# An eight-sublayer network in one launch: the expert router in two halves, one inside the head loop ahead of it, one between the token gathers

### What does this kernel compute?

```python
def _L1_attn_ref(x, W_q, W_k, W_v, W_o):       # linear attention, 16 heads of 64
    ...
    kv = jnp.einsum('bshd,bshe->bhde', k, v)
    attn = jnp.einsum('bshd,bhde->bshe', q, kv) * scale
    out = attn.reshape(B, S, H * Dk) @ W_o.T
    return out

def _moe_forward(hidden_states, gate_w, w1, w2, w3):    # 8 experts, best 2 of each token
    ...
    router_logits = x @ gate_w.T
    expert_weights = jax.nn.softmax(router_logits.astype(jnp.float32), axis=1)
    _, selected_experts = jax.lax.top_k(expert_weights, K)
    ...
    expert_mask = jax.nn.one_hot(top_k_idx, E, dtype=jnp.int32)
    mask_fused = expert_mask.reshape(b, s * K, E)
    count_fused = jnp.cumsum(mask_fused, axis=1)
    ...
    dispatch_mask = (combine_mask != 0).astype(dtype)
    dispatch = jnp.einsum('bsm,bsec->ebcm', hidden_states, dispatch_mask)
    h1 = jnp.einsum('ebcm,emh->ebch', dispatch, w1)
    h3 = jnp.einsum('ebcm,emh->ebch', dispatch, w3)
    expert_out = jnp.einsum('ebch,ehm->ebcm', jax.nn.silu(h1) * h3, w2)
    final = jnp.einsum('ebcm,bsec->bsm', expert_out, combine_mask)
    return final

def _L2_attn_ref(x, Win, bin_, A_log, B, C, Dp, dt, Wout, bout):
    ...
    powers = jnp.exp(logdA[:, :, None] * t)
    k = jnp.einsum('dn,dnl->dl', C * dB, powers)
    k_f = jnp.fft.rfft(k, n=n_fft)
...
x = _layernorm(x + _L1_attn_ref(x, L1_attn_W_q, L1_attn_W_k, L1_attn_W_v, L1_attn_W_o), axis=-1)
x = _layernorm(x + _L1_ffn_ref(x, L1_ffn_gate_w, L1_ffn_w1, L1_ffn_w2, L1_ffn_w3), axis=-1)
x = _layernorm(x + _L2_attn_ref(x, ...), axis=-1)
```

### What does the change do?

- Layer norm 2, the transposes and the router's logits of chunks 0 and 1 move into the loop over the batches; VectorE takes their statistics between kernel terms 28 and 45.
- The router's choice, counts and positions are done for tiles 0 to 7 (first half) and 8 to 15 (second half) apart. The first choice stands right behind the kernel terms, ahead of the statistics of chunks 2 and 3. The second stands between dispatch masks 5 and 6.
- The spectrum of the third layer's kernel goes ahead of the first gather (it stood between the first and the second); the second counts go ahead of the fourth gather.
- ScalarE alone copies the gathered tokens out of PSUM, both banks in one instruction; before, VectorE copied one of the two.
- The unread products (`keep_clock`) between these steps are fewer.

```diff
--- before.py
+++ after.py
@@ -418,6 +417,18 @@
+        HT = NT // 2
+
+        def logits_bank(half):
+            return 2 * half
+
+        def counts_bank(half):
+            return 2 * half + 1
+
+        def comb_bank(t):
+
+            return 0 if t <= HT // 2 else 2 * (t % 2)
+
         def out3_bank(c):
             return 0 if c < 2 else c
...
@@ -862,40 +873,61 @@
+            def router_exp(half):
+                act.wait_ge(s_lsub, half + 1)
+                t = slice(HT * half, HT * (half + 1))
+                a.activation(r_pr[:, t, :], r_lg[:, t, :], ACT.Exp).then_inc(s_lexp, 1)
+
             for b in range(BATCH):
                 if b + 1 < BATCH:
                     gram_keys_out(b + 1)
+                if b == 5:
+                    xT_out(3, 0)
+                if b == 7:
+                    xT_out(3, 1)
                 head_products_out(b)
                 if 1 <= b + 1 < NC:
                     kernel_exp(b + 1)
+                if b == 4:
+                    ln_apply(2, 0)
+                if b == 6:
+                    ln_apply(2, 1)
                 if b >= 2 and b % 2 == 0:
                     l1M_out(b // 2 - 1)
+            router_exp(0)
             l1M_out(NC - 1)
-            for c in range(NC):
-                ln_apply(2, c)
-                if c:
-                    xT_out(3, c - 1)
-            xT_out(3, NC - 1)
-
-            act.wait_ge(s_lsub, 1)
-            a.activation(r_pr, r_lg, ACT.Exp).then_inc(s_lexp, 1)
+            ln_apply(2, 2)
+            ln_apply(2, 3)
+            xT_out(3, 2)
+            xT_out(3, 3)
...
             def combT_out(t):
                 act.wait_ge(s_ctp, t + 1)
-                a.activation(combT[:, t, :], pair_of_banks(2 * (t % 2)), ACT.Copy).then_inc(s_cT, 1)
-
-            for b in range(BATCH):
-                act.wait_ge(s_xdp, 2 * b + 1)
-                a.activation(xd[:, 0:4, b, :], ps[:, 4 + 2 * (b % 2), 0:HALF_SLOTS].rearrange("p (e s) -> p e s", s=CAP),
+                a.activation(combT[:, t, :], pair_of_banks(comb_bank(t)), ACT.Copy).then_inc(s_cT, 1)
+
+            def tokens_out(b):
+                act.wait_ge(s_xdp, 2 * b + 2)
+                bank = 4 + 2 * (b % 2)
+                a.activation(xd[:, :, b, :].rearrange("p (k e) s -> p k e s", k=2),
+                             ps[:, bank:bank + 2, 0:HALF_SLOTS].rearrange("p k (e s) -> p k e s", s=CAP),
                              ACT.Copy).then_inc(s_xda, 1)
-                if b == 0:
-
-                    act.wait_ge(s_kfp, 1)
-                    a.activation(kf, ps[:, 6:8, :].rearrange("p k (m c) -> p (k m) c", c=P), ACT.Copy).then_inc(s_kf, 1)
-                if b:
-                    combT_out(2 * b - 2)
-                    combT_out(2 * b - 1)
+
+            tokens_out(0)
+            act.wait_ge(s_kfp, 1)
+            a.activation(kf, ps[:, 6:8, :].rearrange("p k (m c) -> p (k m) c", c=P), ACT.Copy).then_inc(s_kf, 1)
+            combT_out(0)
+            combT_out(1)
+            router_exp(1)
+            tokens_out(1)
+            combT_out(2)
+            combT_out(3)
+            tokens_out(2)
+            for b in range(3, BATCH):
+                tokens_out(b)
+                combT_out(2 * b - 2)
+                combT_out(2 * b - 1)
...
@@ -1249,45 +1281,50 @@
-            for q in range(NSTATE):
-                kernel_terms(q)
-
-            dve.wait_ge(s_kacc, 2 * NSTATE)
-            v.tensor_scalar(kT[:, 0, 0:1], kT[:, 0, 0:1], cols[:, 18:19], None, ALU.add).then_inc(s_kacc, 1)
-            layer_norm(2)
-            wide = lambda x: x.unsqueeze(2).broadcast_to([P, NT, EXPERTS])
-            dve.wait_ge(s_lg, 1)
-            lg = ps[:, 4, 0:NT * EXPERTS].rearrange("p (t e) -> p t e", e=EXPERTS)
-            link(v.tensor_reduce(r_mx, lg, AX.X, ALU.max))
-            v.tensor_tensor(r_lg, lg, wide(r_mx), ALU.subtract).then_inc(s_lsub, 1)
-            dve.wait_ge(s_lexp, 1)
-            link(v.tensor_reduce(r_sum, r_pr, AX.X, ALU.add))
-            link(v.reciprocal(r_rec, r_sum))
...
-            v.tensor_tensor(r_mask, r_oh, r_s, ALU.add).then_inc(s_mask, 1)
-
-            dve.wait_ge(s_mask, 1)
-            dve.wait_ge(s_cnt, 1)
-            v.tensor_tensor(pair(r_pos), ps[:, 5, 0:NT * EXPERTS].rearrange("p (two b e) -> p b two e", two=2, e=EXPERTS),
-                            pair(r_mask), ALU.mult).then_inc(s_pos, 1)
-
...
+            def router_max(half):
+                dve.wait_ge(s_lg, half + 1)
+                mx, lgs = half_of(half, r_mx, r_lg)
+                lg = ps[:, logits_bank(half), 0:HT * EXPERTS].rearrange("p (t e) -> p t e", e=EXPERTS)
+                link(v.tensor_reduce(mx, lg, AX.X, ALU.max))
+                v.tensor_tensor(lgs, lg, wide(mx), ALU.subtract).then_inc(s_lsub, 1)
+
+            def top_two(half):
+                mx, total, rec, tmax, pr, s, oh, p2, mask = half_of(
+                    half, r_mx, r_sum, r_rec, r_t, r_pr, r_s, r_oh, r_p2, r_mask)
+                dve.wait_ge(s_lexp, half + 1)
+                link(v.tensor_reduce(total, pr, AX.X, ALU.add))
+                link(v.reciprocal(rec, total))
+                link(v.tensor_tensor(pr, pr, wide(rec), ALU.mult))
...
+                link(v.tensor_tensor(s, s, wide(tmax), ALU.is_ge))
+                v.tensor_tensor(mask, oh, s, ALU.add).then_inc(s_mask, 1)
+
+            def positions(half):
+                mask, pos = half_of(half, r_mask, r_pos)
+                dve.wait_ge(s_mask, half + 1)
+                dve.wait_ge(s_cnt, half + 1)
+                counted = ps[:, counts_bank(half), 0:HT * EXPERTS].rearrange("p (two b e) -> p b two e", two=2, e=EXPERTS)
+                v.tensor_tensor(pair(pos), counted, pair(mask), ALU.mult).then_inc(s_pos, 1)
 
             def dispatch(t):
+                dve.wait_ge(s_pos, t // HT + 1)
                 if t >= 4:
...
-            dve.wait_ge(s_pos, 1)
-            for t in range(4):
-                dispatch(t)
-
+            for q in range(28):
+                kernel_terms(q)
+            ln_stats(2, 0)
+            for q in range(28, 45):
+                kernel_terms(q)
+            ln_stats(2, 1)
+            for q in range(45, NSTATE):
+                kernel_terms(q)
+            dve.wait_ge(s_kacc, 2 * NSTATE)
+            v.tensor_scalar(kT[:, 0, 0:1], kT[:, 0, 0:1], cols[:, 18:19], None, ALU.add).then_inc(s_kacc, 1)
+            router_max(0)
+            top_two(0)
+            ln_stats(2, 2)
             dve.wait_ge(s_kps, 1)
             v.tensor_copy(ktok, ps[:, 7, 0:2 * P].rearrange("p (i c) -> p i c", c=P)).then_inc(s_kt, 1)
-            for b in range(BATCH):
-                dve.wait_ge(s_xdp, 2 * b + 2)
-                v.tensor_copy(xd[:, 4:8, b, :], ps[:, 5 + 2 * (b % 2), 0:HALF_SLOTS].rearrange("p (e s) -> p e s", s=CAP)
-                              ).then_inc(s_xdv, 1)
-                if b + 2 < BATCH:
-                    dispatch(2 * b + 4)
-                    dispatch(2 * b + 5)
+            ln_stats(2, 3)
+            positions(0)
+            dispatch(0)
+            dispatch(1)
+            dve.wait_ge(s_rstd, rstd_at(2, NC - 1) + 1)
+            normalise(x_tok, mv, rstd, (NT - 2, NT - 1)).then_inc(s_xtok, 1)
+            for t in range(2, HT - 2):
+                dispatch(t)
+            router_max(1)
+            top_two(1)
+            for t in (HT - 2, HT - 1):
+                dispatch(t)
+            positions(1)
+            for t in range(HT, NT):
+                dispatch(t)
...
@@ -1743,21 +1797,12 @@
-            gram_keys(0)
-            for b in range(BATCH):
-                if b + 1 < BATCH:
-                    gram_keys(b + 1)
-                head_products(b)
-                if b >= 2 and b % 2 == 0:
-                    sum_heads(b // 2 - 1)
-            sum_heads(BATCH // GB - 1)
-            for c in range(NC):
+            def heads_out(c):
                 pe.wait_ge(s_ms, c + 1)
                 for i in range(CT):
                     t = CT * c + i
                     mm = te.matmul(ps[:, c, P * i:P * (i + 1)], xTt(t), l1M[:, t // 2, :], start=True, stop=True)
                 mm.then_inc(s_out, 1)
-            keep_clock(2)
...
@@ -1770,47 +1815,57 @@
-
             def router(c):
                 pe.wait_ge(s_xT, 3 * NC + c + 1)
                 for t in range(CT * c, CT * (c + 1)):
-                    mm = te.matmul(ps[:, 4, EXPERTS * t:EXPERTS * (t + 1)], xTt(t), wT[:, GATE:GATE + EXPERTS],
+                    at = EXPERTS * (t % HT)
+                    mm = te.matmul(ps[:, logits_bank(c // 2), at:at + EXPERTS], xTt(t), wT[:, GATE:GATE + EXPERTS],
                                    start=True, stop=True)
-                if c == NC - 1:
+                if c % 2:
                     mm.then_inc(s_lg, 1)
 
-            pe.wait_ge(s_hs, BATCH * 2)
-            x_transpose(3, 0)
-            keep_clock(1)
-            x_transpose(3, 1)
-            keep_clock(1)
-            router(0)
-            x_transpose(3, 2)
```

(124 more changed lines are left out.)

### What does the profiler show before the change?

The page is one execution under the profiler, slowest core; times in us unless marked ns, Lnnn a source line. Parts: engine busy times, 40 slices in busy tenths (PEclk is TensorE's granted clock), DMA queues, the critical chain, the costliest instruction groups (busy, mean ns, idle before and its releaser), DMA issues.

```text
span 501.0 us, 7398 instructions
## 1 busy us (share of the span) xinstructions
PE 455.4 (91%) x2559; PEld 324.1 (65%) x2559; DVE 310.7 (62%) x834; ACT 214.1 (43%) x427; POOL 200.4 (40%) x236
## 2 busy tenths in 40 slices
PE   6788899899989799999999989989889989999893
PEld 4457578667766577666666659848556645667672
DVE  1597815289854785333333313579786989977785
ACT  1224642694434156333333332200574872463435
POOL 3497498100031589000000001277671325875523
PEclk9899999999999999999999999999999999999998
DMA  6930000400000000022222100000000000000002
GB/s 128 281 84 1 2 1 1 122 2 1 1 1 0 1 1 1 1 62 60 65 68 70 40 2 1 1 0 2 1 1 0 1 1 0 2 0 2 1 1 84
DMA packets 24813, 13.71 MB, mean 27 GB/s; under 512 B 7100, under 2 KB 24392, under 8 KB 24776
## 3 DMA queue, kind: packets, MB, share of 16 engines
q1 hardware_dynamic: 24776, 13.24, 9.9%
HBM read 12.18 MB, written 1.05 MB: 26 GB/s over the span
## 4 chain that ended last, share of the span: by engine, by line
PE 63%; DVE 16%; ACT 6%; POOL 6%; issue 5%; DMA 2%; SPq 1%; ACTq 0%; POOLq 0%; DVEq 0%
PE ps L1870 7%; PE ps L1840 5%; PE ps L1874 5%; PE ps L1899 4%; PE ps L1723 3%; DVE arena_b L1406 3%; PE ps L1684 3%; PE ps L1677 3%; PE ps L1741 3%; PE ps L1731 3%; PE ps L1817 2%; PE ps L1563 2%; DVE arena_a L1341 2%; PE ps L2064 2%; DMA bias_tok<-in_L_attn_bp 2%
## 5 line engine op out<-in xcount | busy, mean ns | idle before, releaser
L589 POOL TENSOR_SCALAR rstd<-mv 128x4 f32<-128x4 f32 x32 | 7.8, 242 | 196.7 <-DVE mv L1145 195.9
L1321 DVE TENSOR_TENSOR arena_a<-ps,arena_b 128x320 f32<-128x320 f32 (+1 forms) x64 | 31.4, 491 | 64.2 <-PE ps L1874 53.3
L917 ACT ACTIVATE arena_b<-ps 128x320 f32<-128x320 f32 (+1 forms) x64 | 27.9, 436 | 58.8 <-PE ps L1870 58.7
L1870 PE MATMUL ps<-arena_b,arena_a 128*128 128x320 f32 x128 | 46.2, 444 | 1.8 <-DVE arena_a L1321 1.0
L1140 DVE TENSOR_TENSOR x_tok<-ps,x_tok 128x512 f32<-128x512 f32 x20 | 13.6, 681 | 43.6 <-PE ps L1899 20.1
L592 POOL TENSOR_TENSOR rstd<-rstd,mhalf 128x4 f32<-128x4 f32 x32 | 34.5, 1080 | 2.7
L656 POOL TENSOR_TENSOR arena_a<-arena_a 128x640 f32<-128x640 f32 x16 | 27.4, 1747 | 17.3 <-DVE arena_a L1294 12.7
L1874 PE MATMUL ps<-arena_b,arena_a 128*128 128x320 f32 x96 | 33.7, 432 | 0.0
L1870 PEld LDWEIGHTS ps<-arena_b,arena_a 128*128 128x128 f32 x128 | 22.8, 189 | 16.5 <-issue 7.4
L1245 DVE SCALAR_TENSOR_TENSOR arena_a<-arena_a 128x128 f32<-128x128 f32 x126 | 33.2, 350 | 0.0
L1150 DVE TENSOR_SCALAR x_tok<-x_tok,mv,rstd 128x128 f32<-128x128 f32 x76 | 24.2, 381 | 10.2 <-POOL rstd L592 9.6
(11 more groups left out here) (290 smaller groups left out, 1073.5 us busy)
## 6 DMA issues: line engine op xcount, KB each, us to landing
arena_a<-in_L_ffn_w SPq DMA_DIRECT2D x16, 192.0 KB, 2.8
arena_a<-in_L_ffn_w SPq DMA_DIRECT2D x8, 224.0 KB, 2.4
x_tok<-in_L_attn_x SPq DMA_DIRECT2D x4, 256.0 KB, 6.8
arena_a<-in_L_ffn_w SPq DMA_DIRECT2D x32, 32.0 KB, 2.5
out<-x_tok SPq DMA_DIRECT2D x4, 256.0 KB, 2.3
arena_a<-in_L_ffn_w SPq DMA_DIRECT2D x2, 256.0 KB, 6.8
arena_a<-in_L_attn_W_q SPq DMA_DIRECT2D x1, 512.0 KB, 5.3
arena_a<-in_L_attn_W_k SPq DMA_DIRECT2D x1, 512.0 KB, 6.6
```

The costliest lines, as they stand in the source:

```text
L917: a.activation(esil[dst, n % 2, :], ps[src, 4 + n % 2, 0:HALF_SLOTS], ACT.Silu).then_inc(s_sil, 1)
L1321: v.tensor_tensor(eh[r, e % 2, j, HALF_SLOTS * hb:HALF_SLOTS * (hb + 1)], ps[r, (6 if full else 4) + m % 2, 0:HALF_SLOTS], esil[r, m % 2, ...
L1870: te.matmul(ps[:, 4 + n % 2, 0:HALF_SLOTS], ew13[e % 2][:, at:at + P], rhs, start=True, stop=True).then_inc(s_eh1, 1)
```

### How long did it take before?

| | before |
|---|---|
| time, median of 3 (lowest to highest) | 501.95 us (501.55 to 502.79) |
| the profiled execution: its own time, its span | 502.75 us, 501.0 us |
| mean granted TensorE clock | 0.993 |
| busy: PE, PEld, DVE, ACT, POOL | 455.4, 324.1, 310.7, 214.1, 200.4 us |
| chain that ended last: PE, DVE, ACT, POOL, issue | 63%, 16%, 6%, 6%, 5% |

### Faster or slower?

Faster: a run takes 2.3% less time than it did.

The changed kernel takes 490.48 us (median of 4; 489.6 to 491.06), the kernel before 502.1 us (median of 4; 501.55 to 502.79): ratio 0.9774, 95% interval 0.9757 to 0.9791. The profiled execution took 491.06 us with a span of 489.3 us and a mean granted clock of 0.992.

What follows compares the result with a forecast made beforehand. One chain from the head loop's end to the first expert was taken as the bound: fourth gather near 169 plus the old 16.7 puts experts near 185.7 instead of 197.44, gain about 11.7; forecast 490.5 us, range 486.5 to 495.5.

Steps and rivals of the forecast that it cites:

- About 4 us of work added to TensorE in the loop: Second layer's head loop: two heads products, two transposes, two router chunks join TensorE's work; last head sum ends near 146.
- The first choice ends near 147: VectorE, router choice of the first half: starts with its logits near 142.4, mask near 147.
- its operations shrink from 0.29 to about 0.25: VectorE, first choice: each of its seventeen operations shrinks from 0.29 to about 0.25 us.
- First dispatch near 152: After the first choice: remaining statistics, the copy for the spectrum and first positions give dispatch 0 near 152.
- second choice from 160 to 166: VectorE, after the last router chunks: the second choice runs from about 160 to 166, then two masks follow.
- fourth gather near 169: TensorE, after the second choice and two masks: the fourth gather starts near 169 instead of 180.78.
- the old pace, 16.7 us: Fourth gather to first expert: keeps the earlier kernel's 16.7 us, so experts start near 185.7.
- GpSimd's ten products of 1.69 us: GpSimd, from the fourth gather on: ten remaining products of 1.69 us need 17, taken as support for the 16.7.
- Nothing behind the experts changes: From the first expert product on: no change, so the gain stays about 11.7 us.
- The strongest way to the other side: TensorE loop: ScalarE's added waits stall some 2 us in seven steps, adding 14, giving 504.5 us; slower had chance 0.03.

### Why was the prediction right?

The main cause. The change gains 11.6 us (502.1 to 490.48), and 8.5 of the 11.2 us that the traces show come from two parts that only gain together: the work of chunks 0 and 1 inside the loop over batches, and the expert choice cut in two halves. Counted from the loop's first product to the first expert product, the stretch takes 101.53 us before and 90.31 after. With the spectrum's new place and ScalarE's copies alone it took 98.80; adding the loop's part without the split gave 98.93, adding the split without the loop's part 98.53. Only with both does the first dispatch mask come forward by 13.3 us (from 68.68 to 55.40). With the loop's part alone the one choice still waits for the last chunk, which came no earlier: the lengthened loop ends 1.9 us later, and TensorE made the spectrum ahead of the last chunks' transposes. That place of the spectrum may have hidden up to 1.6 us of the loop's part, an estimate that no run tests and that would still leave most of the 8.5 to the two together. With the split alone the second choice and its waits come between the masks: from the first mask to the first expert it takes 33.83 instead of 30.11 us, which eats the 4 us that the first mask gained. The changed kernel pays that too (34.91), but against 13.3 us.

Point by point, what had been predicted:

- About 4 us of work added to TensorE in the loop. Right: the last head sum ends 50.0 us after the loop's first product (141.66 + 3.70 - 95.35), before 46.3.
- The first choice ends near 147, its operations shrink from 0.29 to about 0.25. Right: it ends at 146.45; operations of 64 instead of 128 elements take 0.22 and follow each other every 0.26 us.
- First dispatch near 152, second choice from 160 to 166, fourth gather near 169. Right within 1.3 us: 150.75, 160.84 to 166.41, 167.94; 0.56 of that is the profiled start.
- From the fourth gather to the first expert the old pace, 16.7 us. Mis-sized by 1.1: it took 17.72. In the kernel before, masks had been made ahead while TensorE did the spectrum, so its gathers ran every 3.25 us until the stock was used. In the changed kernel there is no stock when the second choice ends, and the gathers follow VectorE's masks, two of some 1.8 us each, so one every 3.6 us. The changed kernel with the spectrum put back behind the first gather (492.37 us) shows the same from the other side: there the gathers started later and took 16.32.
- That GpSimd's ten products of 1.69 us bear out this pace. The number is near, the reason is wrong: GpSimd waited 0.26 us for TensorE in each pair, while VectorE made its masks without a gap. GpSimd has a part in it all the same, as the masks took 1.87 us in the median and 0.81 at the least, and the long ones ran beside its products.
- Nothing behind the experts changes. Right: 303.56 and 303.64 us to the end.
- The strongest way to the other side, ScalarE's waits stalling the loop by 14 us. It didn't come: from 105.7 to 145 us the timeline of the changed kernel lists no idle time of TensorE. Busy time in the loop's stretch, before and after (columns: stretch, its length, busy us and instructions of PE, PEld, DVE, ACT, POOL, granted clock, busy share of the DMA engines, GB/s):

```profile
95.91:139.00 43.09, 41.57 (x338) 28.64 (x339) 34.08 (x130) 27.67 (x41) 0.00 (x0) 1.00 0.05 14
```

```profile
95.35:139.00 43.65, 42.82 (x338) 30.48 (x340) 36.37 (x143) 30.10 (x49) 4.30 (x8) 1.00 0.04 12
```

ScalarE took on 2.4 us and VectorE 2.3 us there, and TensorE is idle for 0.83 us instead of 1.52.

The 12.3 us that the fourth gather gained and the 1.1 us that were lost behind it make the 11.2. The sum held because the prediction followed the start of each step through all engines, but that the time fits to 0.02 us (490.5 forecast, 490.48 measured) is luck: in the traces the stretch gained 11.2 us where 11.7 was forecast (the fourth gather 0.5 more, the pace behind it 1.1 less), and single executions range from 489.6 to 491.06. It had not said that neither part would gain alone.

### What carries over to other kernels?

A choice that needs the logits of all tiles started no earlier here when half of the tiles were ready sooner, and cutting it in two bought 0.3 us while both halves' inputs stood behind the loop: move the first half's inputs under a loop and cut the consumer, and test the two as one change. Look in the trace for an engine that stands idle towards the end of such a loop (here VectorE, 7.1 us ahead of the first statistics) and for a consumer that begins with its first piece. Size fillers that keep TensorE busy by their measured length: with three unread products too many ahead of the counts, the 2.7 us that the spectrum's place and ScalarE's copies gained alone shrank to 0.7.

### What did the runs show of the hardware that I had not expected?

VectorE's operations with two inputs in SBUF stretch while GpSimd multiplies. Sixteen masks in the changed kernel, from its trace (min/median/max ns):

```profile
L1331 DVE TENSOR_TENSOR arena_a<-iota_slot,arena_a x16: 810/1872/1892, 150.7 to 180.4; 128x640 f32<-128x640 f32 x16
```

In the second choice the same shows on a single small operation, and ahead of it on the last two tiles' scaling; timelines of DVE and POOL of the changed kernel:

```profile
153.24 1.54 DVE L1182 TENSOR_SCALAR x_tok<-x_tok,mv,rstd 128x128 f32<-128x128 f32 x2 [0.93 <-POOL rstd L603]
...
161.63 0.22 DVE L1302 TENSOR_REDUCE arena_a<-arena_a 128x8 f32<-128x64 f32 x1 [0.32 <-ACT arena_a L879]
161.88 0.20 DVE L1303 RECIPROCAL arena_a<-arena_a 128x8 f32<-128x8 f32 x1
162.12 1.21 DVE L1304 TENSOR_TENSOR arena_a<-arena_a 128x64 f32<-128x64 f32 x1
163.36 0.22 DVE L1306 TENSOR_REDUCE arena_a<-arena_a 128x8 f32<-128x64 f32 x1
...
153.43 2.48 POOL L667 TENSOR_TENSOR arena_a<-arena_a 128x640 f32<-128x640 f32 x2
156.67 6.58 POOL L667 TENSOR_TENSOR arena_a<-arena_a 128x640 f32<-128x640 f32 x4 [0.76 <-DVE arena_a L1331]
```

`L1304`, a product of 64 elements that took 0.22 us in the first choice, took 1.21 here and ended at 163.33, just behind GpSimd's products (163.25); the reduction and the reciprocal just ahead of it (`L1302`, `L1303`, one input each) ran beside GpSimd's products too and took 0.22 and 0.20, as in the first choice. One input is no safeguard by itself, though: the two scalings of `L1182` (one tensor input) took 1.54 us together beside GpSimd's first products, and before the change, without such products, 0.60:

```profile
152.56 0.60 DVE L1150 TENSOR_SCALAR x_tok<-x_tok,mv,rstd 128x128 f32<-128x128 f32 x2 [1.69 <-POOL rstd L592]
```

The Trainium skill, "SBUF — State Buffer", section "Who interferes with whom", says that a VectorE instruction with two SBUF inputs contends with a GpSimd instruction that reads SBUF, and that one with at most one SBUF input doesn't, outside the two-port modes, which `tensor_scalar` can enter. This trace agrees, with 1.21 against 0.22 us for the product and an unchanged 0.22 and 0.20 for the reduction and the reciprocal; in which mode the scalings ran, no view shows.

TensorE's granted clock fell in the kernel with the spectrum's new place and ScalarE's copies alone and three unread products behind the spectrum (500.72 us). Its busy time and clock by stretch, around the spectrum (columns as above):

```profile
154.00:157.00 3.00, 2.23 (x19) 2.00 (x20) 1.72 (x6) 0.40 (x2) 0.00 (x0) 1.00 0.00 0
157.00:158.00 1.00, 1.00 (x8) 1.00 (x7) 0.90 (x4) 0.00 (x0) 0.00 (x0) 0.64 0.00 0
158.00:160.00 2.00, 2.00 (x12) 2.00 (x11) 1.76 (x8) 0.00 (x0) 0.00 (x0) 0.50 0.04 8
```

With the clock for the most part at 0.50, the lower level of 1.2 GHz, the spectrum's products took 4.5 us (156.14 to 160.61); in the changed kernel, at the full clock, 2.95 us (148.74 to 151.69). TensorE had been idle for 0.77 us from 154 to 157, but that is not shown to be the cause: with three more unread products in that gap (500.76 us), TensorE was busy for all of 154 to 157 and the clock still stood at 0.50 from 157 to 158. Without unread products on either side of the spectrum (498.45 us) it fell again (0.78 from 158 to 160, 0.69 from 160 to 164). What sets it off is open. The last of these kernels kept its gain because the spectrum, slow as it was, ended at 162.76, just ahead of the choice on VectorE (162.96).
